# Mixture-of-experts tail: scatters in runs with one landing each, a later place for part of the shared expert, half planes, and an opening with its parts on VectorE

### Which function is being tuned?

```python
def _L0_tok_ref(x, w_qkv, b_qkv, w_out, b_out):       # x: 4 x 1 x 512 x 256, 16 heads of 16
    q, k, v = split(x @ w_qkv.T + b_qkv)
    return softmax(q @ k.T / sqrt(16)) @ v @ w_out.T + b_out
...
def _L0_ffn_ref(hidden_states, router_weight, e_score_correction_bias, gate_up_proj, down_proj, ...):
    E, K, H, I, SI = (32, 8, 256, 128, 512)
    CAP = 512
    ...
    scores = sigmoid(x @ router_weight.T)
    _, idx = top_k(scores + e_score_correction_bias, K)
    w = scores at idx, divided by their sum, times 2.5
    # the first CAP tokens of each expert keep their slot, the others are dropped
    xe = buf[:E * CAP].reshape(E, CAP, H)
    g, u = split(einsum('ech,eoh->eco', xe, gate_up_proj))
    h = silu(minimum(g, 7.0)) * clip(u, -7.0, 7.0)
    ye = einsum('eci,ehi->ech', h, down_proj)
    routed = segment_sum(ye at each token's slots * w)
    shared = (silu(x @ shared_gate.T) * (x @ shared_up.T)) @ shared_down.T
    return routed + shared

h = _L0_tok_ref(x)                        # attention without a mask
h = concatenate([h, txt], axis=1)         # 4 x 544 x 256
h = h + _L0_attn_ref(layernorm(h))        # causal attention, same form
h = h + _L0_ffn_ref(layernorm(h))         # 2176 tokens
```

### What was edited?

Five things change. (1) GpSimd waits for landings once in a run of scatters, where runs are one expert, then eight of three, three of two, and one; results have six buffers (three of them in storage of the attention layer). (2) TensorE does three chunks of the shared expert before the experts and two (512 and 128 tokens) after: one block of them ahead of the last expert's down, the others behind it. (3) Planes are loaded and added in halves of 9 and 8 tiles, in four buffers; halves 4 to 8 are added between the late shared blocks, and from half 9 on behind them. (4) In the opening, VectorE computes the remainders of the q and k parts, which GpSimd did; v of the first image goes ahead of the maxima, and the text's normalization moves behind the parts. (5) Of the third image's 40 scatters of rows 10 instead of 18 are issued in the last attention step, and 24 instead of 26 before the experts' stage begins.

```diff
--- before.py
+++ after.py
...
-HELD = 26
+EARLY, HELD = 10, 24
...
-                put(*((-0.1, 0) if first else (0.01, 0.15)), [("v", i) for i in range(len(v_pairs))])
+                if not first or projected:
+                    put(*((-0.1, 0) if first else (0.01, 0.15)), v_steps())
...
-                    put(0.0, 1.0, [("sd", 0, i) for i in range(4, 18)])
+                    put(0.0, 1.0, [("sd", 0, i) for i in range(4, EARLY if last else 18)])
...
+        q01, k01, q23, k23 = project_steps()
+        prologue = [("load_x",), ("load_xv",), q01, k01, q23, ("load", 1, 0), k23, ("norm_text",)] + \
+            [("load", 1, g) for g in range(1, G)] + v_steps() + [("text",)] + first_maxima
...
-                ("epilogue", turned(-1, 3) + output_steps() + last_sends(18, HELD) + norm_steps() +
+                ("epilogue", turned(-1, 3) + output_steps() + last_sends(EARLY, HELD) + norm_steps() +
...
-                elif x[0] == "qk":
+                elif x[0] == "qk" and segment != "prologue":
...
+                elif kind == "qk" and segment == "prologue":
+                    step = x[1]
+                    m = ORDER[step]
+                    dve.wait_ge(s_high, step + 1)
+                    nc.vector.tensor_tensor(qk_rest[:, m, 0:S], qk_full[:, m, 0:S], qk_part[:, m, part_at(m, 0), 0:S],
+                                            ALU.subtract).then_inc(s_rest, 1)
+                    for ss in ((step - 1,) if step < 3 else (2, 3)):
+                        if ss >= 0:
+                            mm = ORDER[ss]
+                            dve.wait_ge(s_mid, ss + 1)
+                            nc.vector.tensor_tensor(qk_part[:, mm, part_at(mm, 2), 0:S], qk_rest[:, mm, 0:S],
+                                                    qk_part[:, mm, part_at(mm, 1), 0:S],
+                                                    ALU.subtract).then_inc(s_low, 1)
...
-        NX, NW, NY, NK = 4, 4, 3, 6
+        NX, NW, NY, NK = 4, 4, 6, 8
+        OPENING = 3
+        BATCHES = [range(0, 1)] + [range(n, n + 3) for n in range(1, 25, 3)] + [range(n, n + 2) for n in (25, 27, 29)] + \
+            [range(31, 32)]
...
-        y = sb("y", [P, NY, CT, D], F32)
-        plane = sb("plane", [P, 2, NT, D], F32)
+        y_own = sb("y", [P, 3, CT, D], F32)
+        y_more = rows[:].rearrange("p a t r -> p (a t r)")[:, 0:3 * CT * D].rearrange("p (n c d) -> p n c d", n=3, c=CT)
+        plane = sb("plane", [P, 4, HALF, D], F32)
...
+        HALVES = ((0, HALF), (HALF, NT))
+        PARTS_OF = ((0, 5), (5, HALF), (HALF, 13), (13, NT))
...
+        def y(n):
+
+            return y_own[:, n % NY] if n % NY < 3 else y_more[:, n % NY - 3]
+
+        def sent_batch(k):
+
+            return q_sc[k % 2], 16 * CT * sum(len(BATCHES[i]) for i in range(k % 2, k + 1, 2))
 
         def sent(n):
-
-            return q_sc[n % NY], 16 * CT * (n // NY + 1)
+            return sent_batch(batch_of[n])
...
             def load_plane(col):
                 at = SPARE + T_ALL * (TOPK - 1 - col)
                 tiles = results[at:at + T_ALL, :].rearrange("(n p) d -> p n d", p=P)
-                if col < TOPK - 1:
-                    sp.dma_start(plane[:, col % 2], tiles).then_inc(q_plane[col % 2], 16)
-                else:
-                    for i, (lo, hi) in enumerate(PARTS_OF):
-                        sp.dma_start(plane[:, col % 2, lo:hi], tiles[:, lo:hi]).then_inc(q_last[i], 16)
+                for half, (lo, hi) in enumerate(HALVES):
+                    i = 2 * col + half
+                    if i >= 4:
+                        sp.wait_ge(q_acc, i - 3)
+                    if col < TOPK - 1:
+                        sp.dma_start(plane[:, i % 4, 0:hi - lo], tiles[:, lo:hi]).then_inc(q_plane[i % 4], 16)
+                    else:
+                        for j in (2 * half, 2 * half + 1):
+                            a, b = PARTS_OF[j]
+                            sp.dma_start(plane[:, i % 4, a - lo:b - lo], tiles[:, a:b]).then_inc(q_last[j], 16)
...
-                if col >= 2:
-                    sp.wait_ge(q_acc, col - 1)
...
             for n in range(E):
-                if n > 0:
-                    pool.wait_ge(*sent(n - 1))
+                k = batch_of[n]
+                if k > 0 and n == BATCHES[k][0]:
+                    pool.wait_ge(*sent_batch(k - 1))
                 pool.wait_ge(q_yr, n + 1)
                 spared = results[0:SPARE + T_ALL * min(TOPK, E - n), :]
                 for c in range(CT):
-                    pool.indirect_dma_start(spared, bass.IndirectOffsetOnAxis(place_of[:, n % NK, c:c + 1], 0), y[:, n % NY, c, :], None
-                                            ).then_inc(q_sc[n % NY], 16)
+                    pool.indirect_dma_start(spared, bass.IndirectOffsetOnAxis(place_of[:, n % NK, c:c + 1], 0), y(n)[:, c, :], None
+                                            ).then_inc(q_sc[k % 2], 16)
...
+                if f == 0:
+                    pe.wait_ge(q_xT[min(c, 1)], 16 if c == 0 else 16 * (len(chunks) - 1))
+                if m == 1:
+                    pe.wait_ge(q_sw, 48)
+                if SF * OPENING <= m < SF * OPENING + 2:
+                    pe.wait_ge(q_ul, E - 1 + m % 2)
+                elif m >= 2:
+                    pe.wait_ge(q_shid, m - 1)
+                for half in range(2):
+                    for ch in range(KC):
+                        mm = pe.matmul(gu[m % 2][:, half, 0:wd], s_gu[:, f, ch, half, :], xT[:, ch, at:at + wd],
+                                       start=(ch == 0), stop=(ch == KC - 1))
+                mm.then_inc(q_sgu, 1)
...
+                    if t == tiles_of[OPENING][0]:
+                        pe.wait_ge(q_yr, E)
...
+            for m in range(SF * OPENING):
+                shared_block(m)
+                if m % SF == 1 and m > SF:
+                    shared_down(m // SF - 1)
+            shared_down(OPENING - 1)
...
+                if n == E - 1:
+                    shared_block(SF * OPENING)
                 finish(n)
+            for m in range(SF * OPENING + 1, SF * len(chunks)):
+                shared_block(m)
+                if m % SF == 1 and m // SF > OPENING:
+                    shared_down(m // SF - 1)
+            shared_down(len(chunks) - 1)
...
-            def add_plane(col):
-                if col == 0:
+            def add_half(i, tiles):
+                lo, hi = HALVES[i % 2]
+                dve.wait_ge(q_sadd, tiles)
+                if i >= 2:
+                    dve.wait_ge(q_acc, i - 1)
+                dve.wait_ge(q_plane[i % 4], 16 * (i // 4 + 1))
+                v.tensor_tensor(h[:, lo:hi], h[:, lo:hi], plane[:, i % 4, 0:hi - lo], ALU.add).then_inc(q_acc, 1)
+
+            def add_last(j):
+                lo, hi = PARTS_OF[j]
+                at = HALVES[j // 2][0]
+                if j == 0:
                     dve.wait_ge(q_sadd, NT)
-                else:
-                    dve.wait_ge(q_acc, col)
-                if col < TOPK - 1:
-                    dve.wait_ge(q_plane[col % 2], 16 * (col // 2 + 1))
-                    v.tensor_tensor(h[:], h[:], plane[:, col % 2], ALU.add).then_inc(q_acc, 1)
-                else:
-                    for i, (lo, hi) in enumerate(PARTS_OF):
-                        dve.wait_ge(q_last[i], 16)
-                        v.tensor_tensor(h[:, lo:hi], h[:, lo:hi], plane[:, col % 2, lo:hi], ALU.add
-                                        ).then_inc(q_acc, 1)
+                    dve.wait_ge(q_acc, 2 * (TOPK - 1))
+                dve.wait_ge(q_last[j], 16)
+                v.tensor_tensor(h[:, lo:hi], h[:, lo:hi], plane[:, (2 * TOPK - 2 + j // 2) % 4, lo - at:hi - at], ALU.add
+                                ).then_inc(q_acc, 1)
...
-                col = n - 2 - (E - TOPK)
-                if col >= 0:
-                    add_plane(col)
-            for col in range(TOPK - 2, TOPK):
-                add_plane(col)
+                if n >= E - 4:
+                    add_half(n - (E - 4), tiles_of[OPENING][0])
+            halves = iter(range(4, 2 * TOPK - 2))
+            for m in range(SF * OPENING, SF * len(chunks)):
+                shared_hidden(m)
+                if m < SF * OPENING + 5:
+                    add_half(next(halves), tiles_of[OPENING][0])
+                if m % SF == 1 and m // SF > OPENING:
+                    dve.wait_ge(q_acc, 9)
+                    shared_add(m // SF - 1)
+            shared_add(len(chunks) - 1)
+            for i in halves:
+                add_half(i, NT)
+            for j in range(len(PARTS_OF)):
+                add_last(j)
...
```

More of the change, by code:

```diff
@@ L148, in place_steps, with v_steps @@
         return [("rp",)] + [("rb", i) for i in range(PLACES)]
+    def v_steps():
+        return [("v", i) for i in range(len(v_pairs))]
     def project_steps(tail=TAIL):
@@ L216, in body_steps @@
         return out
[L218 to L222, removed]
```

(87 more changed lines are left out.)

2 lines of the change are left out of this document (1 added, 1 removed).

### What does the profiler show before the change?

How to read it: one execution, slowest core, us unless ns; L and a number is a source line. 1 busy time by engine, 2 the same in 40 slices (tenths; PEclk the granted TensorE clock), 3 DMA queues, 4 the chain that set the end, 5 groups by cost and what they waited for, 6 DMA issues and landing times. The chain is left out here.

```text
span 1102.8 us, 16270 instructions
## 1 busy us (share of the span) xinstructions
PE 885.0 (80%) x5538; PEld 474.1 (43%) x5538; DVE 565.3 (51%) x1588; ACT 466.8 (42%) x967; POOL 430.3 (39%) x451
## 2 busy tenths in 40 slices
PE   3789999999983898979969983399989887896440
PEld 1222433434322455645545653155656554554220
DVE  0668768587613666578578764122233322231555
ACT  3066576576670265464554560001135434342220
POOL 7030030310404030224765767475014445455572
PEclk9599999999996698998999996689999999898675
DMA  5618557295445846575685634743147766575888
GB/s 159 121 50 254 130 166 238 67 274 149 128 163 116 247 102 171 168 213 168 233 270 168 259 117 155 277 176 119 53 135 237 217 207 197 177 234 159 284 273 288
DMA packets 127162, 201.69 MB, mean 183 GB/s; under 512 B 15973, under 2 KB 95333, under 8 KB 127077
## 3 DMA queue, kind: packets, MB, share of 16 engines
q1 hardware_dynamic: 113768, 161.58, 49.9%
q0 software_dynamic: 13312, 39.08, 9.8%
HBM read 98.49 MB, written 101.97 MB: 182 GB/s over the span
## 5 line engine op out<-in xcount | busy, mean ns | idle before, releaser
L1336 POOL DMA_INDIRECT results<-e_y,e_place_of x128 | 144.2, 1126 | 176.4 <-DMA results<-e_y,e_place_of 93.1
L1087 DVE TENSOR_REDUCE t_neg_max<-t_mx 128x1 f32<-128x512 f32 x256 | 165.7, 685 | 76.0 <-PE t_mx L572 73.9
L73 POOL DMA_INDIRECT slot_rows<-r_rows,r_slot_of x160 | 151.4, 947 | 100.8 <-issue 53.6
L813 ACT ACTIVATE t_probs<-t_sc 128x512 f32<-128x512 f32 x256 | 135.4, 599 | 43.7 <-PE t_sc L615 43.3
L1081 DVE CUSTOM_DVE_ANT_0 a_masked<-a_mx,a_mask_q 128x128 bf16<-128x128 f32 (+3 forms) x256 | 116.3, 485 | 60.1 <-PE a_mx L572 58.7
L1393 PE MATMUL e_gu<-e_xgT,e_gate_up 128*128 128x512 f32 x256 | 122.3, 623 | 25.9 <-issue 25.9
L813 ACT ACTIVATE a_probs<-a_sc 128x512 f32<-128x512 f32 (+1 forms) x176 | 90.0, 557 | 76.3 <-PE a_sc L618 74.4
L572 PE MATMUL t_mx<-t_k_stack,t_q_stack 96*128 96x512 bf16 x256 | 104.2, 409 | 22.4 <-issue 14.9
L615 PE MATMUL t_sc<-t_q_stack,t_k_stack 98*128 98x512 bf16 x256 | 91.0, 384 | 6.9 <-ACT t_probs L813 6.0
L572 PE MATMUL a_mx<-a_k_stack,a_q_stack 96*128 96x128 bf16 (+3 forms) x256 | 70.2, 331 | 28.9 <-DMA a_k_stack<-qk_a 17.2
L1406 PE MATMUL e_yp<-e_down,e_hid 128*128 128x256 f32 x256 | 69.3, 419 | 27.3 <-ACT e_y L1448 26.9
(11 more groups left out here) (178 smaller groups left out, 1389.3 us busy)
## 6 DMA issues: line engine op xcount, KB each, us to landing
slot_rows<-t_empty SPq DMA_DIRECT2D x32, 640.0 KB, 5.0
e_xg<-slot_rows SPq DMA_DIRECT2D x32, 640.0 KB, 4.7
results<-a_zeros SPq DMA_DIRECT2D x34, 512.0 KB, 5.1
e_plane<-results SPq DMA_DIRECT2D x7, 2176.0 KB, 9.0
e_gate_up<-in_gate_up SPq DMA_DIRECT2D x32, 256.0 KB, 3.0
qk_t<-t_qk_part SPq DMA_DIRECT2D x32, 192.0 KB, 2.8
qk_a<-a_qk_part SPq DMA_DIRECT2D x24, 204.0 KB, 2.9
e_down<-in_down SPq DMA_DIRECT2D x32, 128.0 KB, 2.2
```

What stands on the lines that cost most here:

```text
L73: return pool.indirect_dma_start(slot_rows, bass.IndirectOffsetOnAxis(slot_of[0:w, bb % 2, t, j:j + 1], 0), rows[0:w, bb % 2, t, :], None)
L813: nc.scalar.activation(probs[:, u, 0:w], sc[bank][:, 0:w], ACT.Exp, scale=SCALE).then_inc(s_exp[bank], 1)
L1087: nc.vector.tensor_reduce(neg_max[:, g % 2, i, hs[0]:hs[0] + len(hs)], src[:, 0:w * len(hs)].rearrange("p (h k) -> p h k", h=len(hs)), AX. ...
L1336: pool.indirect_dma_start(spared, bass.IndirectOffsetOnAxis(place_of[:, n % NK, c:c + 1], 0), y[:, n % NY, c, :], None).then_inc(q_sc[n % ...
```

### How fast was the old version?

| what | value |
|---|---|
| time, median of 3 runs | 1104.9 us (1101.03 to 1104.97) |
| profiled execution | 1104.67 us, span 1102.8 us |
| busy TensorE, VectorE, ScalarE, GpSimd | 885.0, 565.3, 466.8, 430.3 us |
| mean granted TensorE clock | 0.899 of full speed |
| first and last of the experts' scatters issued, in the chain that ended last | 819.77 and 1085.39 us (starts) |
| last plane part landed, last add | 1096.79 and 1096.79 + 1.22 us |
| one plane: size, issue to landing, add by VectorE | 2176 KB, 9.0 us, 4692 ns |

### What did the forecast say?

The prediction took the experts' stage to be bound by GpSimd's scatters, not TensorE. It summed 1105 - 57 (experts) - 25 (chunks moved) - 6 (opening) + 28 (tail) = 1045 us, range 1022 to 1078, with 0.95 for faster.

### What happened to the run time?

The edit saved 7.7% of the run time.

The changed kernel takes 1019.06 us (median, 1014.25 to 1021.58) against 1104.66 us before: a ratio of 0.9227 (95% interval 0.9187 to 0.9267), 86 us faster. The forecast was 1045 us with a range from 1022 us: right in direction, too small by 26 us. The profiled execution, 1014.25 us, is the fastest of the four, so the two profiles lie 90.4 us apart.

A forecast was written before the change was run, and what follows sets the result against it.

The forecast's parts named there:

- the forecast's terms for the experts and the end: Experts' stage and tail: minus 57 us for 32 experts at 6.6 us each, plus 28 us given back at the end.
- those for everything ahead of the first scatter of results: Before the experts: minus 25 us for moving two shared chunks, minus 6 us in the opening.
- The turn of an expert: Experts' stage: one landing for three experts cuts a turn from 8.4 to 6.6 us, 211 us instead of 268, minus 57.
- The forecast's allowance for busier DMA engines: Experts' stage: a turn costs about 6.4 us by its terms, put at 6.6 us because the DMA engines are busier.
- The tail: From expert 24's landing on: planes, seven experts' scatters and stores, about 23 MB, need some 83 us; plus 28 us.
- The forecast's strongest way to a slower kernel: Experts and end: turn stays 8.4 us, shared work, half planes and adds run in series, about 45 us; 1112 us; slower 0.03.
- The start: Before the experts: moving the 512-token chunk and the small one lets the first expert start when its rows land, minus 25 us.
- The opening: Opening: GpSimd's last two remainders take 2.26 us, v's 4.75 us goes into the wait for the stacks; minus 6 us.

### Why was the prediction right in direction and too small?

The forecast was 1045 us, 60 us less than before; the kernel took 1019.06 us, 86 us less. The main cause of the 86 us is the landings that GpSimd no longer waits out. With a wait behind every expert put back, and all else as changed, the kernel took 1061.15 instead of 1019.06 us: 42 us. The stretch from the first scatter of results to the first of expert 25 went from 157.2 to 195.2 us, against 197.3 before the change.

Between the two profiles, 90.4 us apart, the forecast's terms for the experts and the end came to 29 us where 43.4 were measured, and those for everything ahead of the first scatter of results to 31 where 47.0 were measured.

**The turn of an expert: right.** The forecast put it at 6.6 us instead of 8.4, GpSimd's run of three against TensorE's 6.03 us. Between the second expert and the 25th it measured 6.14 us on GpSimd, with TensorE busy without a gap at 6.03 us: the two are in balance, so that by these figures a longer run could have gained no more than 0.11 us an expert; none was tried. The forecast's allowance for busier DMA engines has the right sign but not a shown reason. In the experts up to 25 the median time to a landing rose from 3.0 to 3.8 us, while the data rate rose from 204 to 258 GB/s. But with a wait behind every expert the median was 3.7 us at 206 GB/s, so the mean rate alone does not explain it. The Trainium skill ("DMA: Bandwidth & Descriptors", section "Anatomy of one DMA — SWDGE (gpsimd) path") puts a fixed cost of about 2.0 us on each such transfer, most of it the confirmation of the last write, and 0.3 us on moving 128 KB (an estimate from its formula). The fastest landings here, 2.4 us, agree with that sum; the medians and the slowest, 8.6 us, lie above it, and no run shows which of the two parts grows.

**What the forecast left unsaid: buffers.** A run of three pays only because three further results can be written while it lands. With three buffers instead of six the kernel took 1047.19 us, so of the 42 us some 28 go away again: TensorE then can't work ahead.

**The tail: the step that failed among the experts.** The forecast counted a gain of 57 us for all 32 experts and then added 28 us for the end, because planes, scatters and stores after the landing of expert 24 need about 83 us. That stretch indeed took 82.4 us, but it had taken 85.7 us before the change, so it had nothing to give back. In the forecast's own terms: from the first to the last scatter the time fell from 265.6 to 213.7 us, 51.9 us less (57 forecast), and from the last scatter to the end it rose from 17.4 to 26.0 us, 8.6 us more, where 28 were added. The same stretch should have been compared with itself: the forecast's own figures cut at expert 25, 25 x 6.6 + 83 = 248 us against 283 before, would have said 35 us instead of 29. Measured up to expert 25 the gain is 40.1 us, and 3.3 us more come at the end.

That 83 us came so near is in part luck: the stretch moves 24 MB, not 23, and at the forecast's 270 GB/s that would be 88 us; the rate rose to 290 GB/s. Whether the data sets the stretch is argued and not shown. For it speaks that it took 80.4 to 85.7 us in seven kernels with different work beside it. With a landing behind every expert, though, the same 24 MB took 88.8 us, and in the changed kernel the chain that ended last runs over the late shared blocks and the additions of half planes from 970.86 us on. TensorE's late shared work costs 1.5 us there: with all shared work ahead of the experts the stretch took 80.9 us. The forecast's strongest way to a slower kernel, a turn that stays at 8.4 us and 45 us in series behind the last expert, did not come in either part. (Its 1112 us does not follow from its terms either: 1105 - 25 - 6 + 45 is 1119.)

**The start: the other step that failed, too small and put down to the wrong wait.** The forecast gave 25 us to the two shared chunks moved behind the experts. With all chunks first again the kernel took 1032.52 us, so the move is worth 13 us. It frees TensorE of some 26 us of work, but then the rows haven't landed and TensorE stands 8.0 us for them. Behind that the granted clock was 0.50 of full speed (1.2 GHz) from 753.5 to 760 us, and the first expert's turning, gate and up took 7.7 us where they take 4.7 with all chunks first, another 3 us. The other part is a wait that the forecast didn't count: VectorE waited for the load of h, to which the shared products are added (18.2 us to landing), ahead of the first shared product, which doesn't need h, and TensorE stood behind it. Putting that wait back beside the chunks cost another 10 us (1042.72 us), with TensorE idle for 9.49 us. It showed in the trace of before as a gap of 8.80 us in TensorE. The lines that move it are left out of the diff above:

```diff
             def shared_add(c):
+                if c == 0:
+                    dve.wait_ge(q_h, 16)
...
-            dve.wait_ge(q_h, 16)
```

The time from the last row scatter to the first scatter of results fell by 29.3 us (54.9 to 25.6). That this lies near the 25 us forecast is luck: 15.6 us of it belong to the moved chunks and 10.8 to the wait for h.

**The opening: right mechanism, a little more than said.** The forecast was 6 us. In the two profiles the scores begin 9.1 us earlier: the maxima start at 28.84 instead of 32.92 us, and v and the text's turning no longer stand between them and the scores, for 5.0 us. With the opening of before put back the scores began 10.3 us later and the time rose by some 8 us. **The split of the row scatters** wasn't counted at all. With the old split GpSimd stood 6.9 us idle and its stage took 5 us longer, but the time (1020.64 us) can't be told from the changed kernel's.

Single undoings give 42 + 13 + 8 us, and the wait for h 10 us once the chunks are first: 73 of the 86 us. The rest was not isolated; the split of the row scatters and the half planes, which were not tried alone, can hold part of it. Part can be spread, since five kernels with the same attention layers ended their row scatters between 747.1 and 751.7 us.

### What carries over to other kernels?

Where an engine issues small scatters and waits for each landing, one wait for several is worth the landing times that go away, but only with as many buffers again, so that the next run's results are ready when the last one lands, and here it had come within 0.11 us an expert of the pace of the engine that makes them. Before a give-back is set against a gain, cut both traces at the same event and compare the same stretch: a tail that took 85.7 us before and 82.4 after takes nothing back. And read a diff for waits that move: here one on a load that the first consumer doesn't need was worth 10 us, nearly as much as two chunks of matmuls moved (13 us).

### What did the runs show of the hardware?

A scatter of 128 rows of 1 KB occupies GpSimd for 1.27 us from issue to issue in either kernel, but single issues took up to 4.79 us before and 3.13 us after while planes were being loaded. Its landing was 2.4 us at the fastest and 8.6 at the slowest in either kernel; the median of the 28 behind expert 24, beside the planes, was 4.9 us before and 6.2 after. With TensorE kept busy through the experts the granted clock was 1.00 of full speed (2.4 GHz) from 773 to 850 us and 0.84 over the last stretch; before, where TensorE stood idle for most of the last stretch (26 of 86 us busy), the mean granted was 0.62. In the changed kernel TensorE stood 8.0 us for the first expert's rows, and the clock granted from 753.5 to 760 us was 0.50 (1.2 GHz).
